# The third power table's eighteen products: from DVE to POOL

## What was changed

The eighteen products of the third table are issued on POOL, with the partial products in two scratch areas inside `G2` (free until the loop) where DVE used four areas of `prod`; for each of the two parts POOL issues two multiplications, waits for them, issues the sum or difference and waits again. POOL starts when the coefficients are in the table (`STARTED`) and, for each doubling, when its base is there. ACT waits for POOL's eighteen steps as well before it takes the first slice; DVE's and POOL's loops are the same.

```diff
+        dve_s, act_s, pool_s, ones = sem("dve_steps"), sem("act_steps"), sem("pool_steps"), sem("ones")
...
             def _(pool):
                 nc.gpsimd.memset(powers[:, 0:2, 0, 0], 1.0).then_inc(ones, 1)
                 nc.gpsimd.memset(powers[:, 0:2, 1, 0], 0.0).then_inc(ones, 1)
+                pt = Steps(pool_s)
+                pool.wait_ge(act_s, STARTED)
+                part = G2[:].rearrange("p t h a c -> p t (h a c)")
+                P_ = nc.gpsimd.tensor_tensor
+                for at, (n, have) in enumerate(((1, SCALED), (2, SCALED + 4), (4, POWERS))):
+                    pool.wait_ge(dve_s, have)
+                    of = [powers[:, 2, r, 0:n] for r in range(2)]
+                    by = [bc(base[:, 2, at, r], 1, n) for r in range(2)]
+                    half = [part[:, k, 0:n * SEQ].rearrange("p (a h) -> p a h", h=SEQ) for k in range(2)]
+                    for r, op in enumerate((ALU.subtract, ALU.add)):
+                        pt.inc(P_(half[0], of[0], by[r], ALU.mult))
+                        pt.inc(P_(half[1], of[1], by[1 - r], ALU.mult))
+                        pt.wait(pool)
+                        pt.inc(P_(powers[:, 2, r, n:2 * n], half[0], half[1], op))
+                        pt.wait(pool)
+                assert pt.n == COARSES
...
             # DVE
+                assert st.n == TABLES, st.n
                 dve.wait_ge(act_s, HELD)
-                for at, n in enumerate((1, 2, 4)):
-                    times([powers[:, 2, r, n:2 * n] for r in range(2)], [powers[:, 2, r, 0:n] for r in range(2)],
-                          [bc(base[:, 2, at, r], 1, n) for r in range(2)], lambda k: spread(k, n))
-                assert st.n == TABLES, st.n
                 dve.sem_inc(g_ready, 2)
...
             # ACT
                 act.wait_ge(dve_s, TABLES)
+                act.wait_ge(act_s, HELD)
+                act.wait_ge(pool_s, COARSES)
                 slice_of(0, 0)
...
-ANGLES, COEFFS, SCALED, POWERS, TABLES = 9, 27, 29, 37, 73
-SINES, BASES, COPIED, HELD = 8, 12, 18, 19
+ANGLES, COEFFS, SCALED, POWERS, TABLES, COARSES = 9, 27, 29, 37, 55, 18
+SINES, BASES, STARTED, COPIED, HELD = 8, 12, 16, 18, 19
```

More of the change, by code:

```diff
@@ L121, in tok_phase @@
         loaded, c_loaded = sem("loaded"), sem("c_loaded")
-        dve_s, act_s, ones = sem("dve_steps"), sem("act_steps"), sem("ones")
+        dve_s, act_s, pool_s, ones = sem("dve_steps"), sem("act_steps"), sem("pool_steps"), sem("ones")
         sliced, v1_ready, v2_ready = sem("sliced"), sem("v1"), sem("v2")
@@ L290, in _ @@
                 do(A_.activation(start[high, 1], qr[high], ACT.Copy, scale=-1.0))
+                assert st.n == STARTED
                 for at, (n, have) in enumerate(((1, SCALED), (2, SCALED + 4), (4, POWERS))):
```

## The computation

```python
def _L0_tok_ref(C, log_dt, log_w_real, w_imag, L):
    dt = jnp.exp(log_dt)
    Cc = C[..., 0] + 1j * C[..., 1]
    w = -jnp.exp(log_w_real) + 1j * w_imag
    dtA = w * dt[:, None]
    K = dtA[:, :, None] * jnp.arange(L)
    Cm = Cc * (jnp.exp(dtA) - 1.0) / w
    K = jnp.einsum('chn,hnl->chl', Cm, jnp.exp(K))
    return 2 * K.real
...
h = _L0_tok_ref(x, ...)
h = _layernorm(h + _L0_attn_ref(h, ...), axis=-1)
h = _layernorm(h + _L0_ffn_ref(h, ...), axis=-1)
```

## Baseline

| | before |
|---|---|
| median of 3 runs | 1503.8 us |
| lowest and highest | 1491.55 and 1508.77 us |
| profiled execution, its own time | 1500.95 us |
| its span in the trace | 1498.6 us |
| mean granted TensorE clock | 0.918 |
| busy PE / DVE / ACT / POOL | 1208.7 / 924.0 / 706.4 / 555.3 us |

### Profiler output for the unedited kernel

One profiled execution on the slowest core, in us unless ns is written; L12 is line 12 of the kernel. 1 busy time (PEld: TensorE's weight loads), 2 busy tenths in 40 slices (PEclk: granted clock), 3 DMA queues, 4 the chain that ended last, 5 costly groups with the idle time before them and its releaser, 6 DMA issues. The chain is left out here.

```text
span 1498.6 us, 31586 instructions
## 1 busy us (share of the span) xinstructions
PE 1208.7 (81%) x7526; PEld 844.8 (56%) x7527; DVE 924.0 (62%) x2207; ACT 706.4 (47%) x2129; POOL 555.3 (37%) x573
## 2 busy tenths in 40 slices
PE   0164678888888888767999579999999999997565
PEld 0154445555655565444666357777777777775222
DVE  7996158776886888753888723333333333333687
ACT  3275057666775777744554123333333333332333
POOL 0396322221222122001111156666666666665000
PEclk9977889998998999658999789999999999998798
DMA  4001584555554556202000077787777767774995
GB/s 104 1 0 46 124 150 90 113 115 106 94 117 94 116 102 128 42 19 73 32 25 32 18 248 247 265 267 246 265 267 261 238 230 238 265 252 155 398 400 211
DMA packets 77553, 231.98 MB, mean 155 GB/s; under 512 B 15440, under 2 KB 16337, under 8 KB 75154
## 3 DMA queue, kind: packets, MB, share of 16 engines
q1 hardware_dynamic: 50642, 152.58, 37.3%
q0 software_dynamic: 26816, 78.29, 15.6%
HBM read 245.68 MB, written 68.22 MB: 209 GB/s over the span
## 5 line engine op out<-in xcount | busy, mean ns | idle before, releaser
L1529 PE MATMUL d_pG<-d_W,d_XT 128*128 x1280 | 303.6, 380 | 0.0
L607 ACT ACTIVATE b_E<-b_pS,b_negmax 128x256 f32<-128x256 f32 x512 | 235.6, 474 | 137.8 <-DVE b_negmax L529 137.2
L1529 PEld LDWEIGHTS d_pG<-d_W,d_XT 128*128 128x128 f32 x1280 | 231.3, 191 | 25.1 <-issue 0.2
L1359 DVE SCALAR_TENSOR_TENSOR d_inter<-d_ex,d_pG 128x128 f32<-128x128 f32 x160 | 46.0, 288 | 309.4 <-ACT d_ex L1480 309.4
L529 DVE TENSOR_REDUCE b_negmax<-b_pS 128x2 f32<-128x512 f32 x256 | 172.4, 674 | 83.5 <-PE b_pS L676 77.0
L1398 POOL DMA_INDIRECT d_X<-h,d_sourcec x168 | 163.1, 971 | 118.0 <-DVE d_Y L1367 84.2
L1407 POOL DMA_INDIRECT choices<-d_Y,d_destc x160 | 162.7, 1017 | 58.7 <-issue 52.0
L1543 PE MATMUL d_pY<-d_W,d_interT 128*128 x320 | 164.5, 596 | 2.3 <-issue 1.8
L490 POOL TENSOR_TENSOR b_mul<-b_mul 128x256 f32<-128x256 f32 x32 | 23.2, 726 | 329.3 <-DVE b_mul L525 329.3
L1480 ACT ACTIVATE d_ex<-d_pG 128x128 f32<-128x128 f32 x160 | 44.3, 277 | 181.9 <-PE d_pG L1529 181.9
L552 DVE SCALAR_TENSOR_TENSOR b_D<-b_E,b_mixw 128x256 f32<-128x256 f32 x256 | 122.3, 519 | 5.1
(11 more groups left out here) (264 smaller groups left out, 2144.9 us busy)
## 6 DMA issues: line engine op xcount, KB each, us to landing
d_W<-in_w_experts SPq DMA_DIRECT2D x160, 768.0 KB
b_qk<-qk_parts SPq DMA_DIRECT2D x256, 128.0 KB, 4.6
e_G<-choices SPq DMA_DIRECT2D x16, 2048.0 KB, 11.0
qk_parts<-b_split SPq DMA_DIRECT2D x32, 512.0 KB, 3.3
h<-y SPq DMA_DIRECT2D x16, 256.0 KB, 2.0
out<-e_o SPq DMA_DIRECT2D x16, 256.0 KB, 10.1
d_X<-h,d_sourcec POOLq DMA_INDIRECT x168, 4.1
choices<-d_Y,d_destc POOLq DMA_INDIRECT x160, 4.3
```

What stands on the lines that cost most here:

```text
L607: ins = A_.activation(E[:, j % 2, g, s], pS[:, j % 2, g, s], ACT.Exp, bias=negmax[:, j % 2, g, s:s + 1], accum_out=sums[:, j % 2, g, s:s + 1])
L1529: ins = T_.matmul(pG[:, u % 2, 0:2 * INTER], XT[:, u % 2, j * P:(j + 1) * P], W[:, bass.ds(at, 1), j * 2 * INTER:(j + 1) * 2 * INTER].rear ...
```

## A guess before measuring

DVE's table chain bounds the first 61 us; with the change POOL sets the end, near 50.2 us, 10.4 ahead of 60.66. The sum 1503.8 - 10.4 + 0.4 gives about 1494 us, range 1482 to 1503.

## On the chip

The edit cost 0.57% of the run time.

The kernel became slower: 1512.06 us (median of 16 runs, 1503.10 to 1520.01) against 1504.38 us (16 runs, 1491.55 to 1510.91), a ratio of 1.0057 with a 95% interval of 1.0035 to 1.0079. That is about 8.6 us (0.0057 x 1504.38), between 5 and 12 (the two medians themselves differ by 7.7).

The account below looks back on a forecast made before the run.

Parts of the forecast that it names:

- The path: First 61 us: only DVE's chain of table products precedes ACT's first slice; an earlier end carries through the unchanged loop.
- The work removed from DVE: Third table's eighteen products, 47.51 to 60.66 us: 13.15 us, wholly on the path; DVE would stop at about 47.5 us.
- the two engines would not slow each other: Tables: POOL's and DVE's products run side by side nearly at their own times, as in the loop; 0.4 us allowed.
- The 0.4 us: Tables: allowance for DVE and POOL slowing each other, added to the forecast time.
- POOL's price: Eighteen table products on POOL: 0.725, about 1.19 and 2.11 us by size, 24.2 us in all, waits perhaps 0.7 more.
- The other side: Tables: POOL and DVE take turns, POOL's products take 48 us, tables end at 74, kernel 1517 us; over 1% slower: 0.04.

## Review

### Why the prediction was wrong

**The main cause.** The change made the kernel slower by 8.6 us (0.57%) because DVE's remaining table products and POOL's new ones, all reading SBUF (DVE with two inputs), took turns instead of overlapping. DVE's remaining products grew from 22.2 to 43.8 us, which outweighs the 13.15 us taken off it; ACT's first slice of the tables, with which the next part of the kernel begins, moved from 60.75 to 69.47 us. Five runs bear it out. With POOL's products put after DVE's, DVE's took 0.95 us for 768 elements and POOL's 0.72, 1.26 and 2.34 us for 256, 512 and 1,024. With one input of most of DVE's products in PSUM, those products kept 0.95 us beside POOL's of 2.35 us, and the first slice came at 57.69 us. With DVE's work as before the change and POOL multiplying only in a tile of its own, DVE was stretched all the same (2.9 us for 0.95). With POOL writing but not reading for 21.45 us, DVE lost nothing. And with one operand of a DVE sum in the loop behind the tables moved from PSUM to SBUF, in the kernel before, the sum went from 1.21 to 2.40 us beside POOL and stayed at 1.21 us in the one block in which POOL was idle.

**The path: right.** The prediction said that nothing but the tables stands before ACT's first slice in the first 61 us, and that a shift of their end carries through. It does: the next stage began 8.8 us later (150.23 against 141.44 us) for 8.7 us at the slices.

**The work removed from DVE: right.** The prediction took 13.15 us of third-table products off DVE; DVE no longer had them, and all of them had lain on the path.

**The step that failed: that the two engines would not slow each other.** The prediction read this from the loop behind the tables, where a POOL product of 2.11 us and a DVE sum of 1.21 us start together and both keep their time, and allowed 0.4 us for contention. In the kernel before:

```profile
131.53 2.11 POOL L155 TENSOR_TENSOR a_G<-a_C,a_powers 128x1024 f32 x1
131.54 1.21 DVE L261 TENSOR_TENSOR a_prod<-a_G 128x1024 f32<-128x1024 f32 x1
```

The observation was true, its transfer to the tables was not. The DVE row names the sum's input `a_G`, with buffer numbers left out, and that hides two tiles: G1, which lies in PSUM, and G2, which lies in SBUF. Every DVE instruction of the loop reads one operand from PSUM (`slices` or `G1`), and every DVE product that the change left beside POOL reads two from SBUF. Moving G1 to SBUF, in one line, turned the harmless row into a colliding one.

The 0.4 us stood for the end of the tables. Without contention POOL's 26.5 us of work, begun at 25.8 us, would have ended near 52.3 us; the tables ended at 69.4 us, so this term measured about 17 us. The other row that the prediction named for it, DVE's strided product at 2.23 us in the loop, reads one input from PSUM as well. With G1 in SBUF, where POOL's strided product overlapped it for 1.1 us instead of some 2.2, it took 1.91 to 1.97 us in all blocks but the first. So some 0.3 us of it may be a slowing by POOL; no run isolates them.

The Trainium skill has this rule, in SBUF — State Buffer, section Who interferes with whom: a DVE instruction with two SBUF inputs contends with a GpSimd instruction that reads SBUF and not with one that only writes, and a DVE instruction with at most one SBUF input, outside the two-port modes, does not contend. By that rule the runs agree on all three counts: 3.09 us for 0.95 with two SBUF inputs, 0.95 with one from PSUM, 0.95 beside POOL's memsets, which only write.

**POOL's price: near.** A straight line through rows of 256 and 1,024 elements gave 24.2 us for the eighteen products, and 0.7 us was allowed for waits; alone they took 26.5 us. The 1,024-element row was taken from the loop's product whose two inputs both repeat elements, 2.11 us; the tables' instructions of that size take 2.34. Without contention the end would have been near 52.3 us (25.8 + 26.5) and not 50.2, so this and a start 0.4 us later are 2 us of the miss.

**The other side: the right mechanism, with a price that came near by coincidence.** The prediction gave taking turns as the way to a slower kernel and put the end of the tables at 74 us and the time at 1517 us, by doubling all of POOL's work. But the turns cost the sum of both engines' work: DVE's 22.2 us and POOL's 26.5, begun at 25.6 us, would end at 74.3 us, and with POOL put behind DVE they ended at 74.0. Doubling POOL's work gives the same only because DVE's 22.2 us happen to be near POOL's 24.2. Measured were 69.4 us, some 5 us less, which is the overlap that was left. The prediction gave a chance of 0.04 to a kernel slower by over 1%; the loss of 0.57% lies in its band of within 1%, but on the side of a loss, where the sum had a gain of 0.7%. The time of 1512.06 us lies outside the range of 1482 to 1503.

### What to carry to other kernels

Before work moves from DVE to POOL to run beside DVE, list for each DVE instruction of that stretch where its inputs lie: with two in SBUF, and POOL reading SBUF, count the sum of the two engines' times and not the longer one (here it came out 5 us under the sum of 48.7). POOL took longer for each of these products than DVE, so the move could not pay by turns; it paid when one operand came from PSUM (first slice at 57.69 us against 69.47 us, and 60.75 before the change). A row in which two engines do not slow each other shows it for its operands' memories only, and a name with its buffer number left out can hide two memories. A long, gapless busy time in a profile can be a wait: compare an instruction's duration with that of the same form while the other engine is idle.

### What the runs showed of the hardware

- The turns are not quite whole: one DVE product of 768 elements and one POOL product of 1,024 completed every 3.0 us, where alone they follow each other, waits included, every 0.91 and every 2.37 us, 3.28 together. Some 0.3 us of each pair is done side by side. Which part of an instruction that is, is not shown.
- Neither engine wins: they alternate, one instruction each (ends at 53.20 POOL, 54.02 DVE, 56.21 POOL, 57.03 DVE), so that the engine with short instructions waits for a long one every time. That is why DVE's products of 768 elements beside POOL's of 256 took about 1.5 us and beside those of 1,024 about 3.1 us.
- POOL's time for 1,024 elements differs between instructions that the same count would make equal: 2.11 us for the loop's product whose inputs both repeat elements, 2.34 us for the tables' products and sums, and 2.53 to 2.64 us for the loop's strided product in the kernel before, which always ran beside DVE's work. That the way of reading makes the difference is not shown.
